# Token tiles prepared one group ahead, the first key block transposed in place, and ring loads issued by ScalarE, in an eight-core attention and FFN layer

**Profile.** How to read it: one execution, slowest core, us unless ns; L and a number is a source line. 1 busy time by engine, 2 the same in 40 slices (tenths; PEclk the granted TensorE clock), 3 DMA queues, 4 the chain that set the end, 5 groups by cost and what they waited for, 6 DMA issues and landing times.

```text
span 2034.8 us, 26335 instructions; the slowest of 8 cores (2006.6 to 2034.8 us)
## 1 busy us (share of the span) xinstructions
PE 1661.5 (82%) x9136; PEld 821.6 (40%) x9136; DVE 934.2 (46%) x1639; ACT 736.4 (36%) x1321; POOL 69.1 (3%) x127
## 2 busy tenths in 40 slices
PE   3334498798699769986999779998999988999984
PEld 1112244344344334443444334444444444444441
DVE  2212725465456454545536453354433463433463
ACT  1122244344343433343433443334333343333342
POOL 3000000100100000001000000000100001000000
PEclk8567799899899989998999989999999999999996
DMA  9986511561573166316633164431434413434101
GB/s 191 198 237 226 174 62 43 186 226 63 172 232 136 63 220 215 133 54 205 213 149 116 73 224 169 166 125 62 166 127 163 159 70 126 164 125 166 42 22 42
DMA packets 58210, 290.16 MB, mean 143 GB/s; under 512 B 7504, under 2 KB 7648, under 8 KB 47840
## 3 DMA queue, kind: packets, MB, share of 16 engines
q1 hardware_dynamic: 39168, 234.90, 33.4%
q0 software_dynamic: 18912, 53.58, 10.5%
HBM read 247.12 MB, written 52.43 MB: 147 GB/s over the span
## 4 chain that ended last, share of the span: by engine, by line
PE 59%; DMA 11%; DVE 11%; ACT 8%; issue 5%; DVEq 5%; ACTq 1%; SPq 0%; POOL 0%; POOLq 0%
PE psC L375 22%; PE psA L355 8%; PE psB L355 8%; DMA kscr<-s_xT 7%; PE psT L288 5%; DVEq L718 4%; PE psB L300 4%; PE psA L300 3%; PE psC L300 3%; DVE s_bns L716 3%; DMA s_xs<-xkv 2%; DVE s_acc L804 2%; ACT s_fb L538 2%; PE psA L336 2%; PE psB L336 2%
## 5 line engine op out<-in xcount | busy, mean ns | idle before, releaser
L375 PE MATMUL psC<-s_ring,s_PT 128*128 128x512 bf16 x2112 | 494.1, 387 | 5.8 <-DVE s_acc L771 4.9
L546 ACT ACTIVATE s_PT<-psT 128x1024 bf16<-128x1024 bf16 (+2 forms) x144 | 137.2, 953 | 500.8 <-PE psT L288 500.7
L375 PEld LDWEIGHTS psC<-s_ring,s_PT 128*128 128x128 bf16 x2112 | 205.0, 100 | 235.1 <-issue 26.5
L771 DVE SCALAR_TENSOR_TENSOR s_acc<-s_acc,s_al,psC 128x1024 f32<-128x1024 f32 x112 | 143.4, 1280 | 267.7 <-PE psC L375 267.7
L355 PE MATMUL psA<-s_ring,s_qT 128*128 128x512 bf16 x1088 | 248.9, 382 | 1.3 <-ACT s_qT L569 1.3
L355 PE MATMUL psB<-s_ring,s_qT 128*128 128x512 bf16 (+1 forms) x1088 | 243.0, 378 | 0.0
L288 PE MATMUL psT<-s_ident,s_xhat 128*128 128x128 bf16 x512 | 49.3, 254 | 204.1 <-DVE s_xhat L738 151.0
L524 ACT ACTIVATE s_lns<-s_lns,s_cst 128x1 f32<-128x1 f32 x192 | 56.1, 292 | 366.7 <-DVE s_lns L723 197.3
L355 PEld LDWEIGHTS psB<-s_ring,s_qT 128*128 128x128 bf16 x1088 | 109.3, 101 | 123.4 <-issue 11.1
L355 PEld LDWEIGHTS psA<-s_ring,s_qT 128*128 128x128 bf16 x1088 | 106.6, 98 | 129.4 <-issue 4.3
L288 PEld LDWEIGHTS psT<-s_ident,s_xhat 128*128 128x128 bf16 x512 | 38.4, 114 | 227.3 <-issue 226.2
(11 more groups left out here) (143 smaller groups left out, 1917.0 us busy)
## 6 DMA issues: line engine op xcount, KB each, us to landing
s_ring<-kscr SPq DMA_DIRECT2D x36, 2048.0 KB, 8.2
s_ring<-vscr SPq DMA_DIRECT2D x36, 2048.0 KB, 9.4
s_xs<-xkv SPq DMA_DIRECT2D x64, 512.0 KB, 6.9
vscr<-s_xhat SPq DMA_DIRECT2D x64, 256.0 KB, 5.7
kscr<-s_xT SPq DMA_DIRECT2D x64, 256.0 KB, 3.6
s_xres<-xkv POOLq DMA_DIRECT2D x32, 512.0 KB, 4.6
out<-s_fb POOLq DMA_DIRECT2D x32, 512.0 KB, 2.9
s_ring<-mscr SPq DMA_DIRECT2D x7, 2048.0 KB, 7.8
```

The lines of the kernel that those rows point to most:

```text
L375: mm = pe.matmul(out=ps[2][:, h * 512:(h + 1) * 512], lhsT=PT[u % 2][:, k * 128:(k + 1) * 128], rhs=v[:, k * D + h * 512:k * D + (h + 1) * ...
L546: act.activation(out=dst, in_=psT[nt % 2][:, 0:n], func=AF.Copy).then_inc(done, 1)
L771: v.scalar_tensor_tensor(out=a, in0=a, scalar=f, in1=ps[2][:], op0=ALU.mult, op1=ALU.add).then_inc(v_acc, 1)
```

**Timings so far.**

| what | value |
|---|---|
| median of 3 runs | 2028.56 us (2028.36 to 2212.36) |
| profiled execution, its own time | 2036.38 us |
| its span (core 7) and the cores' range | 2034.8 us, 2006.6 to 2034.8 |
| PE busy | 1661.5 us, 82% |
| DVE, ACT busy | 934.2 us (46%), 736.4 us (36%) |
| DMA busy share in the first four fortieths of the span | 0.9, 0.9, 0.8, 0.6 |
| PE busy in the same four | 0.3, 0.3, 0.3, 0.4 |
| PE busy in most of the later ones | 0.9 |
| chain that ended last | PE 59%, DMA 11%, DVE 11%, ACT 8% |
| in it, stores `kscr<-s_xT` and loads `s_xs<-xkv` | 7% and 2% |
| loads `s_wv<-wv`, issue to landing | 69.8 us |

**Task.**

```python
def attn(x):                       # x already layer-normalised
    q, k, v = x @ Wq, x @ Wk, x @ Wv
    scores = where(causal, q @ k.T / 32, -inf)
    out = layer_norm(softmax(scores) @ v + v, gamma, beta)
    return out @ Wfc + bfc
def ffn(x):                        # 6 experts of rank 16, top 2, and a shared one
    base = x @ base_W.T + base_b
    shared = (x @ shared_A.T) @ shared_B.T
    gate = softmax(x @ router_W.T + router_b)
    w = top2(gate) / (sum(top2(gate)) + 1e-6)
    return base + shared + sum_e w_e * (x @ routed_A[e].T) @ routed_B[e].T
x = x + layernorm(attn(layernorm(x)))
x = x + layernorm(ffn(layernorm(x)))
```

**Change tried.** Only the tiles of block 0 are prepared ahead of group 0. Group `g` prepares the block of group `g + 1`, its eight tiles spread over its `4 (g + 1)` units. The transposes of block 0 are copied into ring buffer 1, where group 0 reads them as keys, and stored with one transfer. Later tiles alternate between two buffers `xT`, so a copy waits for the store two tiles back. TensorE does all eight transposes ahead of the score matrix instead of between its steps. The ring loads move from SyncE to ScalarE's program, the next token load is issued ahead of the store, the weight loads of GpSimd wait for the statistics of three tiles, and the centring of `wv` and the broadcast of `beta` move from after group 0 to before it on VectorE.

```diff
 def pre_tiles(g, i):
 
-    if g == 0:
-        return [16 + 2 * i, 17 + 2 * i] if i < 4 else []
-    if g <= 5 and i < 8:
-        return [16 + 8 * g + i]
-    return []
+
+    n = 4 * (g + 1)
+    return [8 * (g + 1) + j for j in range(8) if g + 1 < NG and j * n // 8 == i]
...
-        betB = sb("betB", [128, NCH * 128], BF16)
...
-        xT = sb("xT", [128, D], BF16)
+        xT = [sb(f"xT{i}", [128, D], BF16) for i in range(2)]
...
+        betB = wvt[1]
...
         def ring_use(it):
 
+
             n = IDX[it]
-            first = n % RING
-            return d_ring[n % RING], 16 * (n // RING + 1 - (1 if first == 0 else 0))
+            if n == 0:
+                return a_m, NCH
+            if n == 1:
+                return a_xt, 8
+            return d_ring[n % RING], 16 * (n // RING + (1 if n % RING > 1 else 0))
...
                 for c in range(NCH):
                     if first:
-                        pre(c)
                         need(d_wqk[c], 32)
...
             pe.wait_ge(d_id, 32)
+            for k in range(8):
+                pre(k)
             score_matrix([0, 1, 2], True)
             score_matrix([3, 4, 5], False)
-            for k in range(8, 12):
-                pre(k)
             score_matrix([6, 7], False)
-            for k in range(12, 16):
-                pre(k)
             queries(0, range(4))
             for g in range(NG):
...
             def x_copy(k, b):
                 act.wait_ge(p_xt, k + 1)
-                if k > 0:
-                    act.wait_ge(d_kst, 16 * k)
-                act.activation(out=xT[:], in_=psT[b][:], func=AF.Copy).then_inc(a_xt, 1)
+                if k >= 10:
+                    act.wait_ge(d_kst[k % 2], 16 * (k // 2 - 4))
+                dst = ring[1][:, k * D:(k + 1) * D] if k < 8 else xT[k % 2][:]
+                act.activation(out=dst, in_=psT[b][:], func=AF.Copy).then_inc(a_xt, 1)
+
+            done = {"s": -1, "av": -1, "q": -1, "x": 8}
+            nxt = 2
+
+            def free_when(n):
+
+                kind, g, b = ITEMS[n]
+                if kind == "M":
+                    return "q", g, p_q, 4 * g + 4
+                u = last_unit(g, b)
+                return ("s", u, p_s, u + 1) if kind == "K" else ("av", u, p_av, u + 1)
+
+            def ring_loads(**now):
+
+                nonlocal nxt
+                done.update(now)
+                while nxt < len(ITEMS):
+                    kind, g, b = ITEMS[nxt]
+                    if kind != "M" and 8 * (b + 1) > done["x"]:
+                        return
+                    if nxt >= RING:
+                        k, idx, s, n = free_when(nxt - RING)
+                        if done[k] < idx:
+                            return
+                        act.wait_ge(s, n)
+                    else:
+                        act.wait_ge(p_m, NCH)
+                    if nxt == RING or kind == "M":
+                        act.wait_ge(d_mst, 16)
+                    if nxt == RING + 1 or (kind == "K" and b == 0):
+                        act.wait_ge(d_k0, 16)
+                    if kind == "K" and b > 0:
+                        act.wait_ge(d_kst[0], 16 * 4 * b)
+                        act.wait_ge(d_kst[1], 16 * 4 * b)
+                    if kind == "V":
+                        act.wait_ge(d_vst[0], 16 * 4 * (b + 1))
+                        act.wait_ge(d_vst[1], 16 * 4 * (b + 1))
+                    src = mscr if kind == "M" else kscr[b] if kind == "K" else vscr[b]
+                    act.dma_start(out=ring[nxt % RING][:], in_=src).then_inc(d_ring[nxt % RING], 16)
+                    nxt += 1
+                    if nxt == RING - 1 and not now:
+                        return
 
...
-            for k in range(8, 12):
-                x_rstd(k + 1)
-                x_copy(k, nt % 2)
-                nt += 1
             for j in range(2):
                 matrix_out(6 + j, j)
-            for k in range(12, 16):
-                x_rstd(k + 1)
-                x_copy(k, nt % 2)
-                nt += 1
+            ring_loads()
             for j in range(4):
                 q_out(0, j)
+            ring_loads(q=0)
             for g in range(NG):
...
+                    ring_loads(s=u, av=u - 3 if u - 3 >= u0 else u0 - 1)
...
+                    done["x"] += len(ks)
...
+                ring_loads(av=u1 - 1)
...
+                    ring_loads(q=g + 1)
...
-            for k in range(16):
+            for k in range(8):
                 x_stats(k + 1)
                 x_hat(k)
+            v.wait_ge(d_small, 16 * NSMALL)
+            for c in range(NCH):
+                v.tensor_copy(out=betB[:, c * 128:(c + 1) * 128],
+                              in_=betT[:, c:c + 1].to_broadcast([128, 128]))
+            v.drain()
+            v.engine_nop().then_inc(v_bet, 1)
+            v.wait_ge(d_wv, 16)
+            for i in range(NCH):
+                w = wv[:, i * D:(i + 1) * D]
+                stats(LO, i, w, None, neg=False)
+                v.drain()
+                v.tensor_scalar(out=w, in0=w, scalar1=ln_col(LO, i, 0), scalar2=None,
+                                op0=ALU.subtract).then_inc(v_wvc, 1)
             for g in range(NG):
...
             def x_store(k):
                 b, s = divmod(k, 8)
                 sp.wait_ge(v_xh, k + 1)
+                x_load(k + 3)
                 sp.dma_start(out=vscr[b][:, s * D:(s + 1) * D], in_=xhat[k % 2][:]
                              ).then_inc(d_vst[k % 2], 16)
-                x_load(k + 3)
 
             def xt_store(k):
                 b, s = divmod(k, 8)
                 sp.wait_ge(a_xt, k + 1)
-                sp.dma_start(out=kscr[b][:, s * D:(s + 1) * D], in_=xT[:]).then_inc(d_kst, 16)
+                sp.dma_start(out=kscr[b][:, s * D:(s + 1) * D], in_=xT[k % 2][:]
+                             ).then_inc(d_kst[k % 2], 16)
 
             for k in range(3):
                 x_load(k)
             for k in range(8):
                 x_store(k)
-                xt_store(k)
-            ring_loads(8)
-            for k in range(8, 12):
-                x_store(k)
-                xt_store(k)
+            sp.wait_ge(a_xt, 8)
+            sp.dma_start(out=kscr[0], in_=ring[1][:]).then_inc(d_k0, 16)
             sp.wait_ge(a_m, NCH)
             sp.dma_start(out=mscr, in_=ring[0][:]).then_inc(d_mst, 16)
-            done["m"] = 0
-            ring_loads(8)
-            for k in range(12, 16):
-                x_store(k)
-                xt_store(k)
-            done["q"] = 0
-            ring_loads(16)
-            nk = 16
             for g in range(NG):
-                u0, u1 = UG[g], UG[g + 1]
-                for u in range(u0, u1):
-                    for k in pre_tiles(g, u - u0):
+                for i in range(UG[g + 1] - UG[g]):
+                    for k in pre_tiles(g, i):
                         x_store(k)
                         xt_store(k)
-                        nk += 1
-                    done["s"] = u
-                    if u - 2 >= u0:
-                        done["av"] = u - 2
-                    ring_loads(nk)
-                done["av"] = u1 - 1
-                ring_loads(nk)
-                done["q"] = g + 1
-                ring_loads(nk)
 
 
         def pool_prog(po):
             po.dma_start(out=ident[:], in_=dr["ident"]).then_inc(d_id, 16)
             po.dma_start(out=maskb[:], in_=dr["maskb"]).then_inc(d_id, 16)
+            po.wait_ge(v_xst, 3)
             for c in range(NCH):
                 po.dma_start(out=wqT[:, c * D:(c + 1) * D], in_=dr["wqT"][c * 128:(c + 1) * 128, :]
                              ).then_inc(d_wqk[c], 16)
```

More of the change, by code:

```diff
@@ L168, in build @@
         d_vst = [sem(f"d_vst{i}") for i in range(2)]
-        d_kst = sem("d_kst")
+        d_kst = [sem(f"d_kst{i}") for i in range(2)]
+        d_k0 = sem("d_k0")
         d_mst = sem("d_mst")
@@ L323, in queries @@
                 m = ring[slot(("M", g, 0))]
[L324 to L327, removed]
+                need(*ring_use(("M", g, 0)))
                 need(*ring_use(("K", g, g)))
@@ L886, in vector_prog @@
                 if g == 0:
[L887 to L899, removed]
                     v.wait_ge(p_cc, 1)
@@ L935, in sync_prog @@
         def sync_prog(sp):
[L936 to L976, removed]
             def x_load(k):
```

**Outcome.** The edit saved 3.9% of the run time.

The changed kernel takes 1949.24 us (median of 4 runs, 1939.68 to 2114.12) against 2028.46 us before (median of 4 runs, one more than in the table above). The ratio is 0.9605, with a 95% interval of 0.9533 to 0.9676. The profiled execution took 1939.68 us; its slowest core is now core 4. The medians of all runs include executions in which one die ran at a lower clock; the ratios leave those out.

The account below looks back on a forecast made before the run. Saturated transfers bound the start while TensorE mostly waits; after 360 us TensorE is near its limit. The terms 70 + 16 + 28 + 15 - 10 = 119 us gained gave about 1910 us, between 1875 and 1950.

Parts of the forecast that it names:

- the start: Prologue: eight of sixteen tiles leave, 45 to 55 us; queries start near 95 us instead of 174.89.
- the second buffer: Groups: a second transpose buffer takes 28 of the 35.5 us spent on the transpose copy.
- the start and the wait for the weights: Before the first queries: 70 us gained net, after some 10 us for the centring waiting on its weights' load.
- the centring: Weight stage: moving the centring of the weights ahead of group 0 removes a 16.1 us wait, counted as 16.
- even spreading: Groups: even spreading and earlier loads take perhaps 15 of the 52.9 us spent on normalised tiles.
- the cost: Group 6 now prepares eight tiles and ScalarE issues the ring loads: 10 us lost.
- The way to the other side: Engine-bound groups: ScalarE stalls before ring loads, some 2 us per 144 units, ending near 2080 us; slower by over 2%: 0.02.

**Why the prediction was right in the main and too large.**

The forecast was 1910 us, 119 us gained, with a range of 1875 to 1950. Measured were 1949.24 us, a ratio of 0.9605 (0.9533 to 0.9676), about 80 us. The direction and the main term, the start, were right; the second buffer was not, and the 119 us are half as much again as the 80 measured. The 1949.24 us lie at the edge of the range, 0.8 us inside, and three of the four runs lie between 1939.68 and 1955.26 us, so that the median fell inside owes something to luck.

**The main cause is the start.** Eight of the sixteen token tiles no longer stand between launch and the first queries. These begin at 95.0 us instead of 175.5 (medians of the eight cores), a gain of 80.5 us. With the new schedule alone put into the kernel before, the first queries came at 115.1 us and the kernel took 0.9728 of the time before (0.9696 to 0.976). So 60 of the 80.5 us come from the tiles that left, and the schedule alone gives about two thirds of the whole gain. The other 20 us come from what else the change does at the start. Copying block 0 in place is one part: its tiles wait for no store and follow one another every 6.3 us instead of about 10, so the eighth begins at 50.45 us instead of 80.31. But only 20 of these 30 us reach the queries, because the last key weights now end the wait, at 69.28 us, after PE has stood for 6.70. The weight loads that GpSimd holds back for three tiles, the token load issued ahead of the store and TensorE's new order at the start were not run apart, so their shares stay open.

TensorE's clock has a part too. Of the 80 us at the start, 65 are idle time of PE and 14 busy time (55 us before, 42 after, by the median of the cores with all matmuls). With the schedule alone PE was busy for 47 us there, at a mean granted clock of 0.74 against 0.71 before: the eight tiles less are worth about 8 us. The other 5 go with the rise of the granted clock to 0.93. What raised it was not tested: in the first 60 us PE is now granted the upper of its two levels throughout (1.00, 2.4 GHz) while it is busy for 16.41 us, against 0.78 at 21.59 us before.

**Step: the start and the wait for the weights, 70 us net.** The forecast had the first queries near 95 us, from 45 to 55 for the eight tiles and 30 to 40 for the score matrix, and they came at 95.0: on core 4 the eighth tile began at 50.45 us, and the first queries followed 43.7 us later, 6.70 of them the wait for the key weights that the forecast left out. (The row of 4.38 us from which it priced the score matrix is of the queries' product, which has the same size.) It took 10 us off because the centring of the value weights waits for its load; this did not show, since with the centring put back behind group 0 the first queries and group 0's units kept their times within 1.3 us. In its place stood a loss that the forecast did not have: the units of group 0 grew from 41.2 to 55.9 us. PE waits 14.59 us for one tile there, behind a token load on which VectorE waits 10.41 us and a store of a normalised tile that took 15.95 us and landed last. Why they land late is not settled. The units now run from 109 to 167 us, beside the last weight loads, at a DMA share of 0.88 against 0.70 before; but with the schedule alone they already took 51.2 us, with a share of 0.69 and only 4.9% of the engines' time in weight loads. So 10 of the 14.7 us came with the schedule, and the weight loads can explain at most the rest; no run took a load away. Net of it the start gave 67.6 us, so the 70 were nearly met by two errors that cancel.

**Step: the centring, 16 us.** It gave 10.2 us. The forecast took the whole wait of 16.1 us for the scaled output weights; it fell to 4.4. With the centring alone put back the wait was 14.1 us and the weight stage 10.1 us longer again. The scaling of the weights stays in that place.

**Step: the second buffer, 28 us of the 35.5 us spent on the transpose copy.** This step failed. The wait for the copy did vanish, from 35.5 to 1.2 us, but it was only the name of the last of several transfers that a tile waits for. With the second buffer as the only change to the kernel before, the ratio was 0.9999 (0.9925 to 1.0073): the wait for the copy was gone, and the wait for the normalised tile had grown from 52.9 to 75.2 us. With the second buffer as the only part taken back out of the change, the ratio was 0.9603 (0.956 to 0.9647) against 0.9605. In the traces it is worth 9 to 11 us in the groups, mostly in groups 1 to 3, which these intervals can't resolve. The forecast took a wait listed under one name for time that would be free, without asking what would end last once it was gone: the next tile's load, or the store that frees the buffer of normalised tiles, which is 13.06 us of the chain at the start of group 1 in the changed kernel.

**Step: even spreading, 15 us.** The size was about right, and the row it was drawn from was not. With the tiles packed into the first eight units again the kernel took 0.9704 of the time before (0.9652 to 0.9755), 17 us more over groups 2 to 6 by the traces. The 52.9 us wait for normalised tiles that the forecast wanted to draw on rose to 74.0. It became more and on average shorter waits, 45 instead of 29, while the wait for the copy went; the two together fell by 13 us. Groups 1 to 5 gained 30 us where the forecast added 28 and 15. The forecast counted waits only. By the median of the cores with all matmuls PE's idle time in these groups fell by 16 us and its busy time by 11, at a mean granted clock of 0.96 against 0.95; and with the tiles packed again, 8 of the 14 us lost in groups 2 to 5 were busy time. So a part of what spreading gives is TensorE's clock and in no list of waits.

**Step: the cost, 10 us.** Group 6, which makes tiles for the first time, is 14.3 us longer, 9 of them idle time of PE and 5 busy time. ScalarE's issuing costs nothing that shows: with the ring loads back on SyncE the ratio was 0.9582 (0.9554 to 0.9611) and groups 1 to 7 kept their times within 2 us.

**The way to the other side,** ScalarE stalling at ring loads by 2 us in each of 144 units, did not happen: the last group, with 32 of the units and no tile work, takes 304.8 us against 305.0. Such a stall occurs once: ahead of group 0's tiles ScalarE waits 5.17 us for the store of M before it may issue a ring load, and it is on the chain of waits. Taking the ring loads off ScalarE didn't shorten group 0's units (59.4 us against 55.9). The forecast's price was also added up wrongly: 2 us in 144 units are 288, which against the 119 gained would end near 2200 us and not 2080.

By the median core the sum is 80.5 + 1.8 - 14.7 + 10.2 + 30.3 - 14.3 + 0.2 = 94 us, where the forecast had 119. The 25 us are the second buffer (about 13 with the spreading), the centring (6), the extra group (4) and the start (2). The timed ratio stands for 80 us, and its interval reaches up to 95.

**What to carry to other kernels.**

Work that must be done before the first useful product is worth moving under later groups even if those groups are nearly full: eight tiles took 60 us at the start, where transfers limit them, and cost 14.3 us inside a group that keeps TensorE over 90% busy. When you speed up one chain of the start, look at what the next product also needs: here the tiles came 30 us sooner, and the key weights let 20 of them through. A wait listed under one buffer's name is worth at most its distance to the next transfer to arrive: before a second buffer is counted as a gain, look at which load or store comes next, and expect the wait to take its name. When a stage is moved earlier, ask what it then runs beside: group 0's units lost 15 us, 10 of them with the schedule alone. And compare TensorE's busy time and granted clock too, not the waits alone.

**What the runs showed of the hardware.**

Whether the 2 MB loads share one queue with the small token loads and stores or have one of their own made no difference: 0.9582 (0.9554 to 0.9611) on one queue, 0.9605 (0.9533 to 0.9676) on two, with the same 34.4% and 34.5% of the DMA engines' time. The forecast had put no gain on the separate queue, and none shows. The Trainium skill, page DMA: Bandwidth & Descriptors, section Issuing engines are not separate DMA queues, says that DMAs started by different engines run on the same 16 DMA engines and interleave, and that starting them from several only saves issue time. By that rule the separate queue should change nothing, and the two ratios agree.

The weight loads, which convert from float32 to bf16, take much of the engines' time: between 60 and 170 us of the changed kernel the queue that carries them took 49.4% of the engines' time for 8.51 MB, the queue of plain token transfers 34.9% for 11.78 MB, about twice the engine time for each byte written. They read two bytes for each one that they write, and their packets are half as large (4935 for 8.51 MB against 3402 for 11.78), so whether the conversion, the bytes read or the packets cost the time was not separated. The queues in that stretch (queue, kind: packets, MB, share of 16 engines):

```profile
q0 software_dynamic: 4935, 8.51, 49.4%
q1 hardware_dynamic: 3402, 11.78, 34.9%
```
